# Dense and node loops of two groups, a token ring of two, and the rank matmuls ahead of the first half of the down product

## What was changed

The loop body of the node and dense phases holds two groups instead of four (ten turns instead of five in the node phase, nine instead of four in the dense phase). The rings `tok` and `idx` and the semaphores of the scatters hold two groups instead of four, so that `tok` of a group waits for the scatters of two groups before. On PE, in each body, the rank matmuls of g-2 stand ahead of the first half of the down product of g instead of behind it.

```diff
--- before.py
+++ after.py
@@ -39,7 +39,6 @@
 NF = FF // 128
 NGR = NT // 2
 NSMALL = 8
-GU = 4
 CAP = N + P
 ETILES = 2 * N // P + NE
 SPARE = NE
@@ -147,8 +146,7 @@
 
     def __init__(self, k, off):
         self.k, self.off = k, off
-        self.i, self.b, self.turn = GU * k + off, off % 2, GU // 2 * k + off // 2
-        self.q, self.qturn = off % GU, k + off // GU
+        self.i, self.b, self.turn = 2 * k + off, off % 2, k + off // 2
 
     def plus(self, n):
         return Group(self.k, self.off + n)
@@ -163,12 +161,11 @@
 
     for g in range(first):
         body(Group(0, g))
-    turns = (NGR - 2 - first) // GU
-    with eng.Fori(0, turns) as k:
-        for u in range(GU):
-            body(Group(k, first + u))
-    for g in range(first + GU * turns, NGR + extra):
-        body(Group(0, g))
+    with eng.Fori(first // 2, (NGR - 3) // 2) as k:
+        body(Group(k, 1))
+        body(Group(k, 2))
+    for g in range(NGR - 2, NGR + extra):
+        body(Group((NGR - 3) // 2, g - (NGR - 3)))
 
 
 def node_phase(nc, c, used, x, w, kv_d, s1_d, qm_d):
@@ -1226,7 +1223,7 @@
         LG1, LB1, FB2, LG2, LB2, GAM = range(6)
         s1, qm, xt = (sb(n, [P, 2, 2, D]) for n in ("s1", "qm", "xt"))
         h, hb = (sb(n, [P, 2, 2, D]) for n in ("h", "hb"))
-        tok = sb("tok", [P, GU, 2, TW])
+        tok = sb("tok", [P, 2, 2, TW])
         r, rh, mix = (sb(n, [P, 2, D]) for n in ("r", "rh", "mix"))
         qT, hT, tokT = (sb(n, [128, KC, 2 * P]) for n in ("qT", "hT", "tokT"))
         fT = sb("fT", [128, NF, 2 * P])
@@ -1247,7 +1244,7 @@
         rank = sb("rank", [P, 2, NE])
         picked = sb("picked", [P, 2, 2, NE])
         placef = sb("placef", [P, 2, 2])
-        idx = sb("idx", [P, GU, 4], I32)
+        idx = sb("idx", [P, 2, 4], I32)
         earlier = sb("earlier", [P, P], BF16)
         ones = sb("ones", [P, P], BF16)
         cell = sb("cell", [1, 1])
@@ -1256,8 +1253,8 @@
         pmix, pffn, pl, pk = ps("pmix"), ps("pffn"), ps("pl"), ps("pk")
 
         s_w, s_c = sem("weights_in"), sem("small_in")
-        s_s1, s_qm, s_x = ([sem(f"{n}{b}") for b in range(2)] for n in ("s1_in", "qm_in", "x_in"))
-        s_sent = [sem(f"tokens_out{b}") for b in range(GU)]
+        s_s1, s_qm, s_x, s_sent = ([sem(f"{n}{b}") for b in range(2)]
+                                   for n in ("s1_in", "qm_in", "x_in", "tokens_out"))
         s_spare = sem("spares_out")
         names = ("set", "h", "h_link", "tok_link", "route_link", "hb", "mixn", "mixx", "r2", "mix_link", "tok", "base", "logit_shift",
                  "logit_exp", "qT_psum", "qT", "hT_psum", "hT", "tokT_psum", "tokT", "mixed", "ffn", "hidden", "gelu",
@@ -1345,8 +1342,8 @@
                 for t in range(2):
                     pool.indirect_dma_start(
                         out=xp.tok_d[:, :],
-                        out_offset=bass.IndirectOffsetOnAxis(ap=idx[:, m.q, 2 * k + t:2 * k + t + 1], axis=0),
-                        in_=tok[:, m.q, t, :], in_offset=None).then_inc(s_sent[m.q], 16)
+                        out_offset=bass.IndirectOffsetOnAxis(ap=idx[:, m.b, 2 * k + t:2 * k + t + 1], axis=0),
+                        in_=tok[:, m.b, t, :], in_offset=None).then_inc(s_sent[m.b], 16)
 
             def hidden_bias(g):
                 pool.wait_ge(S["h"], g.i + 1)
@@ -1370,7 +1367,7 @@
                 if prv:
                     m = g.plus(-1)
                     pool.wait_ge(S["tok"], m.i + 1)
-                    pool.tensor_tensor(c.slots[:, ds(2 * m.i, 2), 0:D], r[:, :, :], tok[:, m.q, :, 0:D], ALU.add
+                    pool.tensor_tensor(c.slots[:, ds(2 * m.i, 2), 0:D], r[:, :, :], tok[:, m.b, :, 0:D], ALU.add
                                        ).then_inc(S["base"], 1)
                 if here:
                     pool.wait_ge(S["mixn"], g.i + 1)
@@ -1387,8 +1384,8 @@
             reciprocal_root(Group(0, 0), HIDDEN)
             hidden_bias(Group(0, 0))
             group_bodies(pool, body, 3, 5)
-            for b in range(GU):
-                pool.wait_ge(s_sent[b], 64 * ((NGR + GU - 1 - b) // GU))
+            for b in range(2):
+                pool.wait_ge(s_sent[b], 64 * ((NGR + 1 - b) // 2))
 
         @block.vector
         def _(dve):
@@ -1463,9 +1460,9 @@
 
             def tokens_3(g):
                 wait(dve, S["tokT_psum"], g.i - 1)
-                if g.within(GU, NGR):
-                    dve.wait_ge(s_sent[g.q], 64 * g.qturn)
-                normalised(g, TOKEN, r, tok[:, g.q, :, 0:D], S["tok"])
+                if g.within(2, NGR):
+                    dve.wait_ge(s_sent[g.b], 64 * g.turn)
+                normalised(g, TOKEN, r, tok[:, g.b, :, 0:D], S["tok"])
 
             def mix_1(g):
                 dve.wait_ge(S["mixed"], g.i + 1)
@@ -1535,8 +1532,8 @@
                 cnt.mark(dve.tensor_tensor(pm[:, 3, :], top[:, 0, :], top[:, 1, :], ALU.add))
                 yield
                 dve.wait_ge(S["route_link"], cnt.at)
-                dve.tensor_scalar(tok[:, g.q, :, D], best[:, 0, :], -1.0, float(NE), ALU.mult, ALU.add)
-                dve.tensor_copy(tok[:, g.q, :, D + 1], xp.home[:, ds(2 * g.i, 2)])
+                dve.tensor_scalar(tok[:, g.b, :, D], best[:, 0, :], -1.0, float(NE), ALU.mult, ALU.add)
+                dve.tensor_copy(tok[:, g.b, :, D + 1], xp.home[:, ds(2 * g.i, 2)])
                 cnt.mark(dve.tensor_scalar(pm[:, 3, :], pm[:, 3, :], 1e-12, None, ALU.max))
                 yield
                 dve.wait_ge(S["route_link"], cnt.at)
@@ -1561,9 +1558,9 @@
                 cnt.mark(m)
                 dve.wait_ge(S["place_link"], cnt.at)
                 cnt.chain(dve.tensor_reduce(placef[:, :, :], picked[:, :, :, :], AX, ALU.add))
-                if g.within(GU, NGR):
-                    dve.wait_ge(s_sent[g.q], 64 * g.qturn)
-                dve.tensor_copy(idx[:, g.q, :], placef[:, :, :].rearrange("p k t -> p (k t)")
+                if g.within(2, NGR):
+                    dve.wait_ge(s_sent[g.b], 64 * g.turn)
+                dve.tensor_copy(idx[:, g.b, :], placef[:, :, :].rearrange("p k t -> p (k t)")
                                 ).then_inc(S["place"], 1)
 
             def body(g):
@@ -1691,16 +1688,16 @@
                             x = pe.matmul(ph[f % 2][:, 0:2 * P], W1[:, cc, f * 128:(f + 1) * 128], hT[:, cc, :],
                                           start=cc == 0, stop=cc == KC - 1)
                         x.then_inc(S["hidden"], 1)
+                if old:
+                    ranks(g.plus(-2))
                 if here:
                     wait(pe, S["r2"], g.i)
                     for f in range(NF):
                         pe.wait_ge(S["gelu"], g.i * NF + f + 1)
                         down(0, (f,))
-                if old:
-                    ranks(g.plus(-2))
                 if prv:
                     pe.wait_ge(S["tok"], m.i + 1)
-                    turn(pT[0], tok[:, m.q, :, :], "tokT_psum")
+                    turn(pT[0], tok[:, m.b, :, :], "tokT_psum")
                 if here:
                     down(1, range(NF // 2))
                 if prv:
```

## The program it belongs to

```python
def _L0_gnn_ref(x, edge_index, ...):
    x_new = _transformer_conv(x, edge_index, Wq, bq, Wk, bk, Wv, bv, Wskip, bskip)
    h = _layernorm(x + x_new, ln1_g, ln1_b)
    ffn = jax.nn.gelu(h @ W1 + b1, approximate=False) @ W2 + b2
    return _layernorm(h + ffn, ln2_g, ln2_b)
...
xn = _layernorm(x, axis=-1)
x = x + _L0_gnn_ref(xn, edge_index, ...) + _L0_mix_ref(xn[None], ...)[0]
tokens = _layernorm(x, axis=-1)
# _moe: top 2 of 8 experts
probs = softmax(tokens @ router_w.T)
rw, re = top_k(probs, 2); rw = rw / sum(rw)
out = tokens + sum over e of combine[:, e] * (gelu(tokens @ w1[e] + b1[e]) @ w2[e] + b2[e])
x = x + out
```

## Baseline

| | before |
|---|---|
| median of 3 runs | 2731.75 us (2727.91 to 2731.91) |
| the profiled execution | 2731.91 us, span 2730.2 us |
| PE busy | 2174.8 us (80%) |
| DVE busy | 2083.8 us (76%) |
| ACT busy | 1314.6 us (48%) |
| POOL busy | 1421.7 us (52%) |

### Its profile

The page is one execution under the profiler, slowest core; times in us unless marked ns, Lnnn a source line. Parts: engine busy times, 40 slices in busy tenths (PEclk is TensorE's granted clock), DMA queues, the critical chain, the costliest instruction groups (busy, mean ns, idle before and its releaser), DMA issues. The chain is left out here.

```text
span 2730.2 us, 51332 instructions
## 1 busy us (share of the span) xinstructions
PE 2174.8 (80%) x9168; PEld 1496.5 (55%) x9169; DVE 2083.8 (76%) x6464; ACT 1314.6 (48%) x4776; POOL 1421.7 (52%) x1563
## 2 busy tenths in 40 slices
PE   7999956787887777877778778748999999388880
PEld 3555443555555555555555455527888887266660
DVE  4666534999999999999999999945888887444446
ACT  1222220577776677666777677753444443122220
POOL 2222202776666666666666666403777777244440
PEclk9999987899999999999999999979999999599995
DMA  3333303776666666666666666423221222233338
GB/s 103 104 102 104 96 24 101 236 231 195 192 195 200 198 193 191 195 197 201 194 191 194 205 199 200 137 85 110 70 76 58 75 70 63 62 96 97 100 84 288
DMA packets 196244, 390.09 MB, mean 143 GB/s; under 512 B 41501, under 2 KB 113453, under 8 KB 196065
## 3 DMA queue, kind: packets, MB, share of 16 engines
q0 software_dynamic: 97024, 259.51, 33.6%
q1 hardware_dynamic: 91026, 121.99, 14.2%
q10 hardware_dynamic: 8015, 6.92, 0.8%
HBM read 326.99 MB, written 61.11 MB: 142 GB/s over the span
## 5 line engine op out<-in xcount | busy, mean ns | idle before, releaser
L867 POOL DMA_INDIRECT e_kv<-kv_rows,e_idx x880 | 859.8, 977 | 499.9 <-ACT e_wv L1049 226.1
L1049 ACT ACTIVATE e_wv<-e_kv,e_ex 128x65 f32<-128x65 f32 x3520 | 871.7, 337 | 127.2 <-PE e_pa L1112 124.0
L1102 PE MATMUL e_pq<-slots,e_ohT 125*128 x1760 | 505.9, 412 | 64.1 <-DVE e_ohT L899 49.3
L1112 PE MATMUL e_pa<-e_wv,e_oh 128*125 128x260 f32 x1760 | 507.6, 412 | 14.2 <-ACT e_wv L1049 5.7
L1102 PEld LDWEIGHTS e_pq<-slots,e_ohT 125*128 125x128 f32 x1760 | 322.8, 198 | 213.6 <-issue 176.7
L911 DVE TENSOR_TENSOR e_prod<-e_pq,e_kv 128x512 f32<-128x512 f32 x440 | 297.7, 677 | 68.2 <-issue 49.3
L1112 PEld LDWEIGHTS e_pa<-e_wv,e_oh 128*125 128x125 f32 x1760 | 304.6, 193 | 78.8 <-ACT e_wv L1049 14.4
L917 DVE TENSOR_REDUCE e_score<-e_prod 128x8 f32<-128x512 f32 x440 | 297.3, 676 | 4.5 <-issue 1.0
L1811 POOL DMA_INDIRECT expert_rows<-m_y,m_dest x108 | 127.6, 1182 | 189.9 <-DVE m_y L1893 182.5
L932 DVE SCALAR_TENSOR_TENSOR slots<-slots,e_keep,e_pa 125x260 f32 x440 | 208.9, 475 | 15.6 <-PE e_pa L1112 9.2
L1665 PE MATMUL d_pffn<-d_W,d_fT 128*125 128x256 f32 x800 | 188.2, 384 | 0.0
(11 more groups left out here) (288 smaller groups left out, 3389.0 us busy)
## 6 DMA issues: line engine op xcount, KB each, us to landing
e_rb<-step_rows SPq DMA_DIRECT2D x55, 512.0 KB, 5.4
e_kv<-kv_rows,e_idx POOLq DMA_INDIRECT x880, 3.8
m_tk<-token_rows SPq DMA_DIRECT2D x108, 126.0 KB
kv_rows<-n_kv SPq DMA_DIRECT2D x50, 252.0 KB
f_ya<-expert_rows SPq DMA_DIRECT2D x25, 448.0 KB
n_xt<-in_x_dram SPq DMA_DIRECT2D x25, 250.0 KB
skip_rows<-n_s SPq DMA_DIRECT2D x50, 125.0 KB
mixq_rows<-n_qm SPq DMA_DIRECT2D x50, 125.0 KB
```

What stands on the lines that cost most here:

```text
L867: pool.indirect_dma_start(out=kv[:, k.ring, s, j, :], out_offset=None, in_=kv_d[:, :], in_offset=bass.IndirectOffsetOnAxis(ap=idx[:, k.rin ...
L1049: m = act.activation(w4[:, j, h, :], kv[:, k.ring, s, j, D + h * VH:D + (h + 1) * VH], ACT.Copy, scale=ex[:, k.ring, h, 2 * s + j:2 * s + ...
L1102: m = pe.matmul(pq[s % 2][0:EP, j * D:(j + 1) * D], ohT[:, s % OR, j, :], c.slots[:, ds(n + 1, 1), 0:D].rearrange("p a d -> p (a d)"), sta ...
L1112: m = pe.matmul(pa[s % 2][0:P, 0:SLOT], oh[:, s % OR, j, :], wv[:, k.place(s), j, :], start=j == 0, stop=j == 1)
```

## Timing with the edit

The kernel now needs 1.7% more time.

| | before | after |
|---|---|---|
| median | 2731.26 us (2727.91 to 2731.91, 4 runs) | 2777.68 us (2770.55 to 2781.04, 4 runs) |
| the profiled execution | 2731.91 us, span 2730.2 us | 2779.77 us, span 2777.9 us |
| first to last d_r addition of the dense phase | 457.2 us | 503.4 us |

The ratio is 1.0169, 95% interval 1.0147 to 1.0192: 46.4 us slower. The time came in the dense phase: from the first to the last d_r addition (the starts are 1858.54 and 2315.73 us before, 1859.81 and 2363.22 us after) it grew by 46.2 us. The node phase shows nothing of its loops: the first dense addition is only 1.3 us later.

The account below looks back on a forecast made before the run. The prediction took a loop across PE and DVE to set each dense group's time. Its terms, 44 + 15 + 1, gave about +60 us less a little for overlapping waits: 2789 us, range 2758 to 2815.

Parts of the forecast that it names:

- the ring of two: Dense phase: d_tok waits for the scatter of two groups earlier, but is ready before PE wants it; no term of its own.
- Ranks first: Dense phase: PE waits for d_hits, then runs pffn before turning d_tok; +2.4 us, -0.5 returned, in 23 groups, +44 us.
- The loops: Dense phase: nine turns instead of four make five more back branches, 3.07 us each, +15 us.
- its way to lose: POOL's earlier chain removes PE's wait and shorter loop bodies give back issue time: about 2728 us; chance of faster 0.03.
- +1: Last term of the sum, about 1 us; the node phase's five more turns were counted at 0 to +5 us.

## Review

### Why the prediction was right in its sum and wrong in its terms

The prediction was 2789 us, range 2758 to 2815, slower; the time was 2777.7 us. Its sum held, and none of its three terms did.

**The main cause of the 46 us is the ring of two, which the prediction priced at nothing.** Cut to two slots and nothing else changed, the rings of tok and idx made the kernel 52 us slower (2783.2 against 2731.5 us), more than the whole change. With the ranks already in front, at loops of four, the ring took it from 2745.9 to 2783.8 us, 38 us. The prediction had the wait itself right, from a landing time of 4.3 us: it put d_tok at 2010.2 us where PE had turned it at 2008.46, some 1.7 us later, and the trace shows 1.84 us of waiting on average in 21 groups. The step that failed is the conclusion behind it, that PE wants d_tok later anyway and so the wait costs nothing. Of PE that was true: it waited for d_tok once, 0.6 us. But d_tok has more behind it than this one consumer. DVE waits there in order: everything behind d_tok on DVE moved too, d_h and d_mix, and POOL's additions and scatters hang on d_mix. A second circle closed that PE has no part in: last scatter issued, landed, d_tok, d_mix, POOL's two additions, two scatters, two reciprocal roots, two scatters, 20.2 us around, against 18.4 us of an undisturbed group before. With extra matmuls in PE's stops, which hold the clock up, 18 groups in a row took 20.0 to 20.4 us each. The circle is shown by its rows and by a run that shortens it: the last scatter issued about 1 us sooner, the extra matmuls kept, took 10 us (2774.4 to 2764.6; relative to the kernel before, intervals of 1.0140 to 1.0174 and 1.0091 to 1.0138). It didn't take the 17 us expected. Half of the groups stayed at 20.1 to 20.8 us, and in one of them read in full the next d_r addition waited 1.53 us for PE, so the circle is the longest by a small margin only. Ranks first alone had groups of 18.7 to 19.1 us, not far below it. How the two interlock from group to group was not taken further.

The Trainium skill, "DMA: Bandwidth & Descriptors", section "Anatomy of one DMA", puts most of a transfer's fixed cost, some 2 us, into the receipt of the write, after which alone the semaphore is raised. The trace shows 4.2 us from issue to landing for scatters whose own issue takes 1.2 us, and a waiter that starts only then; how much of it is the receipt no run here separates.

**Ranks first was oversized: +44 us forecast, 14.4 us alone, nothing clear of the noise on top of the ring.** The prediction said that PE would stand still for d_hits and then have the first half of pffn ahead of the turn of d_tok, 2.4 us more a group, of which 0.5 would come back. The mechanism was read rightly: PE stood for d_hits (2.16 us at 2001.58 in the changed kernel) and had the 3.70 us of pffn only behind that. What was undervalued is what comes back. POOL's chain starts from DVE, not from PE, so a later PE lets POOL get ahead, and with ranks first alone DVE's wait for POOL all but vanished (24.2 us in 19 groups became 3.5 us in 2, from 1900 to 2340 us). d_hits came 9.1 us after the d_r addition instead of 10.6: 1.5 us back per group where 0.5 was counted. And with a ring of two PE's later turn lies beside the longer circle of the scatters: with the ranks put back behind, the changed kernel took 2778.4 us, its own time again. Its profiled dense phase was 6 us shorter then, so a few us of the ranks may be hidden in the noise, but not 44.

**The loops had the wrong sign: +15 us forecast, 5 to 6 us less measured, each within the noise but the same in two pairs of runs.** The prediction took the three stops of DVE, 9.2 us labelled "issue", as the price of a back branch, and multiplied. It named the other reading, that they belong to the length of the body, only as its way to lose. That reading held: with bodies of two groups the nine turns show no such stop, and the instruction queue q14 moved 5 packets between 1900 and 2300 us where bodies of four moved 30. Each of the three stops before had three of these packets within the 14 us around it. Putting bodies of four back into the changed kernel brought 25 packets and two stops of 3.3 us at d_r again, and 2783.8 instead of 2777.7 us. So the stops go with fetches of instructions, and not with the number of turns. The Trainium skill, "Advanced Engine Details and Errata", section "Control Flow Timing", gives a branch about 51 ns and a compare-and-branch 108 ns; no run here times a branch by itself. Its section "ISA Cache" there tells of two lines of 256 instructions. DVE's trace has some 118 instructions a group, so by an estimate a body of four has 470, which all but fills two such lines, and a body of two has 236; that fits the packets, which cease in the loop of two.

**The clock was not in the prediction.** After a stop of some 2.2 us for d_hits the granted clock fell to 0.54 over the following 3.5 us, that is mostly the lower level, 1.2 GHz, and the first half of pffn took 5.18 instead of 3.70 us. Eight such stretches stand in the changed kernel's loop (2021 to 2333 us). The Trainium skill, "TensorE: Matmul & The Clock Gate", section "What's actually happening", says that the slow state is the default and activity releases it; the trace agrees: with extra matmuls in the stops no stretch was left in the loop. Removing them took 3 us (2777.7 to 2774.4 us, within the noise), since a short group had followed each long one and the period of 20.2 us was set elsewhere. With the ring alone the same cure gave 9 us (2783.2 to 2774.4 us), and 41 us of the ring's cost stayed.

So the sum was 60 us from +44, +15 and +1, and the measured 46 us is a ring worth 38 to 52 us, ranks worth 14 us without the ring and none clear of the noise with it, loops worth -5 to -6 us. That the prediction's interval held the time is luck: the ring was put 38 to 52 us too low, the ranks 30 to 44 us and the loops 20 us too high, and these errors nearly cancel.

### What to carry to other kernels

When a wait is added to an engine that runs in order, don't ask only whether its first consumer is late anyway; follow everything behind it on that engine, and see whether a chain leads back to the thing waited for. If one does, a new circle exists, and its length is to be added up and set beside the group's time: here 20.2 us against 18.4. Delays in two parallel circles need not add: with loops of four one was worth 14 us alone, the other 52, both 52. And a stop labelled "issue" at loop turns should be laid beside the instruction queue's packets before it is multiplied by a number of turns.

### What the runs showed of the hardware

- A loop body of four groups brought 25 to 30 packets on the instruction queue q14 in 400 us and stops of about 3 us on DVE at loop turns; a body of two groups brought 5 packets, none of them from 1995 to 2315 us, and no stop.
- Stops of PE of 2.0 to 2.4 us, in half of the groups or more, went with stretches of 3.4 us at the 1.2 GHz level, mostly in every second group of the changed kernel's loop. In such a stretch 16 matmuls took 5.18 us instead of 3.70. About 0.4 us of standing instead of 2.2 us kept the clock at 1.00 for 380 us.
- The time from a scatter's issue to its landing was 4.4 us at the median before and 4.2 after (1900 to 2300 us), and 4.0 to 4.6 us in all runs.
